# Loading compact rows in the iteration that stores their last block, with the last two stores back to back

### Which function is being tuned?

```python
    x = _layernorm(x + _L0_attn_ref(x, ...), axis=-1)      # Mamba2-like scan
    x = _layernorm(x + _L0_ffn_ref(x, ...), axis=-1)       # 8 small experts
    x = _layernorm(x + _L1_attn_ref(x, L1_attn_W_q), axis=-1)
    x = _layernorm(x + _L1_ffn_ref(x, ...), axis=-1)
...
    # _L1_ffn_ref, K = 2 of E = 8
    expert_weights, expert_indices = jax.lax.top_k(router_probs, K)
    expert_weights = expert_weights / (jnp.sum(expert_weights, axis=-1, keepdims=True) + 1e-09)
    for e in range(E):
        w_e = jnp.sum(jnp.where(expert_indices == e, expert_weights, 0.0), axis=-1)
        h = jax.nn.relu(x_flat @ w1[e].T + b1[e])
        y = h @ w2[e].T + b2[e]
        out = out + w_e[:, None] * y
```

### Which lines change?

The load of unit m moves from iteration 26 + m to iteration 25 + m, where it stands behind the store of block 22 + m, the one that completes it. So five loads (0 to 4) stand in the loop, four before. Behind the loop the order was: store 27, load 4, load 5, store 28, load 6, store 29, load 7. It becomes: store 27, load 5, store 28, store 29, load 6, load 7. The waits within the functions are the same.

```diff
@@ -572,16 +572,16 @@
                     store_y(NBK - 1)
                 if n >= NBK + 3:
                     store_c(n - 3)
-                if n >= NBK + SLIP + 4:
-                    load_c(n - NBK - SLIP - 4)
+                if n >= NBK + SLIP + 3:
+                    load_c(n - NBK - SLIP - 3)
                 if n - 4 in SUM_AT:
                     store(SUM_AT[n - 4])
-            for n in range(last - 3, last):
-                store_c(n)
-                if n == last - 3:
-                    load_c(n - 1 - NBK - SLIP)
-                if n < last:
-                    load_c(n - NBK - SLIP)
+            store_c(last - 3)
+            load_c(UNITS - 3)
+            store_c(last - 2)
+            store_c(last - 1)
+            load_c(UNITS - 2)
+            load_c(UNITS - 1)
             for u in range(NT // NB, NT):
                 back(u)
             for u in range(NT // NB, NT):
```

### What does the profiler show before the change?

The page is one execution under the profiler, slowest core; times in us unless marked ns, Lnnn a source line. Parts: engine busy times, 40 slices in busy tenths (PEclk is TensorE's granted clock), DMA queues, the critical chain, the costliest instruction groups (busy, mean ns, idle before and its releaser), DMA issues.

```text
span 651.4 us, 9029 instructions
## 1 busy us (share of the span) xinstructions
PE 498.9 (77%) x2551; PEld 395.5 (61%) x2551; DVE 416.5 (64%) x1183; ACT 371.1 (57%) x736; POOL 309.4 (48%) x406
## 2 busy tenths in 40 slices
PE   3666879898989898795756799799968997999200
PEld 2655657686867777684535676568846775777100
DVE  4929879888787887567441356886637576675114
ACT  4254655757474756543131377679848779888104
POOL 0233644445445354652776058047701785135745
PEclk9667989989797988797586799999979899999755
DMA  7042506060506060400112546579666898797532
GB/s 245 24 142 81 212 8 213 10 212 9 196 10 213 9 213 10 146 3 0 47 46 78 184 143 183 175 221 294 224 205 195 243 281 235 217 254 247 148 123 103
DMA packets 37633, 94.41 MB, mean 145 GB/s; under 512 B 9984, under 2 KB 10464, under 8 KB 36208
## 3 DMA queue, kind: packets, MB, share of 16 engines
q1 hardware_dynamic: 33488, 85.31, 41.8%
q0 software_dynamic: 4096, 8.53, 4.2%
HBM read 67.93 MB, written 32.95 MB: 155 GB/s over the span
## 4 chain that ended last, share of the span: by engine, by line
PE 38%; POOL 19%; DVE 16%; issue 11%; ACT 9%; DMA 6%; SPq 1%; DVEq 0%; ACTq 0%; POOLq 0%
POOL x_sorted L1879 7%; PE ps L971 5%; PE ps L421 4%; DVE acc L1416 3%; PE ps L422 3%; PE ps L423 3%; POOL xs L1898 3%; ACT x L636 2%; PE ps L877 2%; POOL y_back L1886 2%; PE ps L909 2%; PE ps L898 2%; DMA stage<-w_split 2%; PE ps L1096 2%; PE ps L895 2%
## 5 line engine op out<-in xcount | busy, mean ns | idle before, releaser
L1879 POOL DMA_INDIRECT x_sorted<-x,pos x64 | 63.9, 999 | 51.4 <-DVE ej L70 24.2
L1677 DVE TENSOR_TENSOR x_lo<-acc,x_hi 128x512 fp32r<-128x512 f32 x60 | 41.2, 687 | 43.3 <-ACT x_hi L1323 43.3
L1416 DVE SCALAR_TENSOR_TENSOR acc<-raw,convw_sb,acc 128x512 f32<-128x512 f32 x72 | 58.1, 809 | 6.5 <-ACT raw L1188 5.2
L421 PE MATMUL ps<-wst,stage 128*128 128x512 f32 x120 | 51.9, 433 | 11.0 <-DMA stage<-w_split 8.5
L636 ACT ACTIVATE x<-x,shiftln,rstdln 128x128 f32<-128x128 f32 x80 | 32.9, 487 | 34.2 <-POOL shiftln L630 34.2
L422 PE MATMUL ps<-wst,stage 128*128 128x512 f32 x120 | 48.5, 404 | 0.0
L423 PE MATMUL ps<-wst,stage 128*128 128x512 f32 x120 | 48.4, 403 | 0.0
L971 PE MATMUL ps<-Wu_sb,h 128*128 128x128 f32 x256 | 44.3, 327 | 4.9 <-DVE h L1530 4.9
L1319 ACT ACTIVATE acc<-ps,bsel 128x512 f32<-128x512 f32 x60 | 42.0, 700 | 6.2 <-PE ps L423 6.1
L971 PEld LDWEIGHTS ps<-Wu_sb,h 128*128 128x128 f32 x256 | 38.8, 230 | 9.8 <-DVE h L1530 6.4
L1323 ACT ACTIVATE x_hi<-ps,bsel 128x512 fp32r<-128x512 f32 x60 | 42.4, 706 | 0.0
(11 more groups left out here) (280 smaller groups left out, 1537.0 us busy)
## 6 DMA issues: line engine op xcount, KB each, us to landing
stage<-w_split SPq DMA_DIRECT2D x60, 512.0 KB, 4.9
w_split<-wst SPq DMA_DIRECT2D x8, 1024.0 KB, 9.7
xg<-x_sorted SPq DMA_DIRECT2D x30, 264.0 KB, 3.7
x_sorted<-in_pad SPq DMA_DIRECT2D x6, 1056.0 KB, 8.3
rows<-decay_rows SPq DMA_DIRECT2D x8, 512.0 KB, 5.3
y_compact<-z SPq DMA_DIRECT2D x11, 256.0 KB, 4.2
y_back<-z SPq DMA_DIRECT2D x9, 256.0 KB, 2.3
wraw<-in_w1T SPq DMA_DIRECT2D x8, 256.0 KB, 9.0
```

What stands on the lines that cost most here:

```text
L421: pe.matmul(dst, a_hi, b_hi, start=start, stop=False)
L1416: s_tap.inc(V.scalar_tensor_tensor(out=a, in0=raw[:, i, k:k + TILE], scalar=convw_sb[:, i, k:k + 1], in1=a, op0=ALU.mult, op1=ALU.add))
L1677: V.tensor_tensor(h1_lo[i], h1[i], h1_hi[i].bitcast(F32), ALU.subtract).then_inc(s_hlo, 1)
L1879: L.indirect_dma_start(xs_d[b][:, :], bass.IndirectOffsetOnAxis(ap=pos[b][:, k, c:c + 1], axis=0), x3[b][:, c, :], None).then_inc(s_scat, 16)
```

### What were the times without the change?

| | before |
|---|---|
| median of 3 runs | 654.46 us |
| the profiled execution's own time | 653.19 us |
| its span in the profile | 651.4 us |
| granted TensorE clock, mean | 0.864 |
| busy: PE / DVE / ACT / POOL | 77% / 64% / 57% / 48% of the span |
| chain that ended last: PE / POOL / DVE / issue / ACT / DMA | 38% / 19% / 16% / 11% / 9% / 6% |
| scatters of put_c (L1886) | 32, 32.3 us busy, first at 579.1 us, last at 626.5 us |
| GpSimd idle ahead of them for the row numbers (dc) | 12.1 us in 4 waits |
| median from issue to landing: weights (512 KB) / compact store (256 KB) / its row numbers (2 KB) | 5.8 / 4.2 / 5.3 us |

### What was expected?

The chain of waits was taken to run through SP, then GpSimd alone from 607.52 us. The last block comes 8 us late, less 3.5 us of GpSimd room, plus half a us for the clock: 5 us more, 659.5 us, range 655.5 to 664.

### Faster or slower?

The edit cost 2.1% of the run time.

The kernel after the change takes 670.03 us (median of 4 runs, 663.73 to 674.55), the kernel before 654.02 us (4 runs) beside it. The ratio is 1.0211, with a 95% interval of 1.0128 to 1.0294: slower by 8 to 19 us, 13.8 us in the middle. (One of the four executions after was disturbed and is left out of the ratio, which is why it is smaller than the quotient of the medians.) The profiled execution took 672.22 us, its span is 670.4 us; that is 19.0 us more than the span before.

A forecast was written before the change was run, and what follows sets the result against it.

The forecast's parts named there:

- what the later iterations add: SP's loop after the first moved load: each following iteration adds a landing less shorter waits, net 1.5 us, three times.
- how much of the lateness is absorbed: From block 29's weights to the end: 2 us absorbed before the last block, about 3.5 us by GpSimd before unit 6.
- the first wait: SP at load 0, behind the index store: up weights of block 26 go out at about 572.2 us, 5.5 us late.
- a landing of 5.67 us: Index store in SP's loop: its landing takes 5.67 us, during which SP and the next weight load stand still.
- 2.2 us that SP waits for TensorE anyway: SP ahead of the down weights: existing wait for TensorE, 17.8/8 = 2.2 us, deducted from each following iteration's landing.
- 2 us for other waits: SP's stores in each following iteration: shorter waits there take another 2 us off the added landing, by estimate.
- a lateness of 10 us at the weights of block 29: SP's weight load for block 29, before at 591.02 us: comes 10 us late, making the last block 8 us late.
- GpSimd's room ahead of unit 6: GpSimd's scatters near the end: about 3.5 us of room before unit 6, leaving 4.5 us of the last block's 8 us.
- half a us: TensorE near the end: its clock falling in longer gaps adds half a us to the total.
- The rival for the other side: Stores land in 2.5 us, TensorE barely delayed, GpSimd starts earlier, last unit 2 us sooner: 652.5 us; faster 0.08.

### Why the kernel became slower, and by more than was forecast

The forecast was 659.5 us, 5 us more than before, in a range of 655.5 to 664 us, for this reason: each moved load makes SP stand until the store it has just issued has landed, and the next weight tile stands behind it. The kernel took 670.03 us, a ratio of 1.0211. The direction and the mechanism were right; the size of two terms was not: what the later iterations add (1.5 us forecast, 2.9 us measured for each), and how much of the lateness is absorbed (5.5 us forecast; in the traces 1.0 us came on top instead). The time lies outside the range.

**The main cause: SP is one program, and a wait in it holds everything behind it.** After the change SP stood four times, 22.2 us in all, in front of a compact load for the row numbers' store issued just before, and TensorE stood 2.1 to 4.7 us in front of each of the four weight tiles that followed. Adding only that wait to the kernel before, with every load and store left in its place, made it 1.58% slower (10.3 us, interval 8.7 to 12.0). Moving the loads in the loop, with the old order behind it, made it 2.01% slower (13.1 us, interval 11.0 to 15.3), which is the slowdown of the change within the intervals. The 3 us between those two are hardly clear of the intervals; they fit the issue of the load itself, which in the first of these kernels runs inside the wait and in the second comes behind it: their weight loads are 9.8 and 11.0 us apart.

**The step that failed: what the later iterations add.** The forecast took the first wait at 5.5 us and each of the next three at 1.5 us: a landing of 5.67 us, less 2.2 us that SP waits for TensorE anyway, less 2 us for other waits. The landing was about right: SP stood 5.9 us in each of these three iterations (17.7 us in all). The deductions were not: in the same three iterations the kernel before waits 5.8 us for TensorE, 2.7 us for the row numbers on VectorE and 0.4 us in a store, 3.0 us an iteration and not 4.2 us. The wait for TensorE was 1.9 us of it, where the 2.2 us came from 17.8 us in eight waits counted from 540 us on; the further 2 us had been an estimate and measured 1.0 us. 5.9 - 3.0 = 2.9 us is the net, where the forecast had 1.5 us, and the distance of the weight loads shows the same 2.9 us: 11.0 us an iteration instead of 8.1 us. Over three iterations that is 8.7 us in place of 4.5 us.

**The first wait: right.** The up weights of block 26 go out 11.41 us after those of block 25, before 5.61 us: 5.8 us later against a forecast of 5.5 us. Taken alone, though, in the kernel before, one such wait cost 1.3 us of total time (-1.2 to 3.8 us), so whether a single one gets through to the end isn't shown.

**The second step that failed: how much is absorbed.** Of a lateness of 10 us at the weights of block 29 (5.8 + 8.7 = 14.5 us in the traces), 2 us were to be absorbed on the way and 3.5 us by GpSimd's room ahead of unit 6. In the traces nothing was absorbed in sum: from the up weights of block 29 to the last scatter it is 36.43 us after (609.33 to 645.76) and 35.44 us before (591.02 to 626.46). Two things met there. From the last product (627.82 us, before 606.02 us) to the last scatter it takes 17.94 us instead of 20.44 us, so 2.5 us came back where 3.5 us were forecast. With the old order of the last stores and only the loads in the loop moved, that way took 14.36 us: by these traces GpSimd's room was worth 6.1 us, and the new order took 3.6 us of it. And the way from the weights of block 29 to the last product, on which 2 us were to be absorbed, grew from 15.0 to 18.5 us. TensorE had stood 3.73 us, and the block then began at the lower clock level of 1.2 GHz, where products follow each other at 0.43 us instead of 0.23 us. The timeline of TensorE after and before shows this at the start of block 29 (columns: start, us):

```profile
616.59 0.63 PE L423 MATMUL ps<-wst,stage 128*128 128x512 f32 x1
617.02 0.63 PE L1093 MATMUL ps<-Win_hi,stage 128*128 128x512 f32 x1
```

```profile
596.86 0.39 PE L423 MATMUL ps<-wst,stage 128*128 128x512 f32 x1
597.08 0.40 PE L1093 MATMUL ps<-Win_hi,stage 128*128 128x512 f32 x1
```

That block, from its first product to the last one of all, took 12.22 us instead of 9.71 us. The whole 2.5 us lie ahead of 621.18 us, where the higher level is back (5.58 us instead of 3.07 us for the same products); from there on both kernels take 6.64 us. So the clock cost 2.5 us here, where the forecast had half a us. The other 1.0 us lies ahead of the block: its first product starts 6.27 us behind the issue of its up weights, before 5.29 us.

That an idle TensorE is put back to 1.2 GHz is also what the Trainium skill says ("TensorE: Matmul & The Clock Gate", "What's actually happening"). The trace agrees for block 29, and for blocks 27 and 28, where the clock fell within 0.7 us of the first product behind waits of 4.65 and 2.09 us. Behind the 2.62 us ahead of block 26 it stayed at the higher level, and so it did in the kernel with only the wait added, where TensorE stood 3.56 us and the granted clock from 580 to 600 us was 1.00. The length of a single wait alone doesn't tell in these runs whether the clock falls.

**The sum of the profiled executions.** 3.8 us lie ahead of the change, 5.8 us come with the first wait, 8.7 us with the next three iterations, 1.0 us behind them: 19.3 us at the last scatter, of 19.0 us in the span. Without the first term it is 15.5 us, beside 13.8 us (8 to 19 us) by the timed runs.

**The early loads earned nothing.** Measured from the up weights of block 25, the last ones ahead of the change, the load of unit 0 went out 3.3 us earlier than before (9.70 instead of 12.99 us behind them). GpSimd was in a layer norm until 578.7 us and scattered the unit at 578.84 us, in the kernel before at 579.14 us. Unit 1 came at 588.42 us instead of 588.71 us. All later units were late, as the blocks that complete them were: unit 2 at 600.54 us instead of 594.37 us.

**The order of the last stores is not the main cause.** It was expected to matter only through GpSimd's room, and with that part alone the kernel ran at 0.9999 of the time before (0.9968 to 1.0030). With the loop late it is not free: GpSimd stood 5.22 us ahead of unit 6 after the change, and 0.88 us with the old order behind the changed loop. By these two traces that is some 3.6 us of the 19.0 us. The timed runs (1.0211, 1.0128 to 1.0294, and 1.0201, 1.0168 to 1.0234) are too wide to show it or to exclude it.

**The rival for the other side, that stores land in 2.5 us,** did not occur in the loop. There the row numbers' stores took 4.9 to 7.4 us; only at the end, with no weights in flight, one took 2.37 us. With the store issued ahead of the 512 KB of down weights the kernel was 0.95% (6.2 us, interval 3.7 to 8.8) slower than before.

### What carries over to other kernels?

Where one queue of instructions feeds an engine, count a wait in it at the price of everything behind it, and put what the bottleneck needs next ahead of the wait. Issuing a load one iteration later than its data are ready may cost nothing, while issuing it as early as possible can cost the whole landing of a store. The Trainium skill has the short form of it ("DMA: Bandwidth & Descriptors", "Rules for kernel authors"): issue early and wait late; the trace agrees, where a wait of 5.55 us directly behind the issue replaced one that had been covered by an iteration of 8.1 us.

To price an added wait that recurs, deduct only waits that the same iterations show, one by one (here 3.0 us an iteration, not 4.2 us); once the queue is the bottleneck, those deductions are used up and the remainder adds up over the iterations. And an order that costs nothing while an engine has room (0.9999) can cost once another part of the change has used that room up.

### What did the runs show of the hardware that was not expected?

- The 2 KB of row numbers took 4.9 to 7.4 us from issue to landing in the loop, as long as the 512 KB of weights (5.3 and 6.0 us) that travel beside them, and 2.37 us once no weights were in flight. With the store ahead of the down weights it took 3.9 to 6.0 us.
- The compact loads of 256 KB that SP issued right behind such a wait landed in 2.4 to 2.6 us, in the kernel before, with other transfers just issued ahead of them, in 3.5 to 7.0 us. So unit 1 was not late, although its load went out at 585.29 us instead of 580.73 us: its row numbers landed in 2.5 us instead of 6.9 us.
- With the waits in place the DMA engines were less busy, not more: 0.60 of the time from 580 to 600 us after the change, 0.93 before, as these rows of the two kernels show (columns: window, its length, busy us of PE, PEld, DVE, ACT and POOL, granted clock, DMA share, GB/s). The granted clock of that stretch was 0.91 instead of 1.00: from about 593.9 us, behind the TensorE wait of 4.65 us, products follow each other at 0.43 us, from about 597 us on at 0.23 us again.

```profile
580.00:600.00 20.00, 13.42 (x56) 10.67 (x57) 7.50 (x20) 11.01 (x21) 6.72 (x7) 0.91 0.60 190
```

```profile
580.00:600.00 20.00, 18.48 (x87) 14.04 (x87) 12.41 (x27) 17.13 (x32) 11.83 (x12) 1.00 0.93 286
```
